# Attention outputs multiplied by reciprocals on GpSimd for every chunk instead of the last one only

## The edit

VectorE's function `normalise` becomes `invert`: it only takes the reciprocals of the denominators, and writes them to the SBUF buffer last_inv, not back to the bank. A new `normalise` on GpSimd multiplies o_sb by them a quarter at a time, two quarters ahead of step 5 (or 17) and two ahead of step 7 (or 19) of each group of 26 steps. TensorE waits for two of these multiplies before Oa and for all four before Ob, and VectorE waits, before it writes last_inv again, for the multiplies of the chunk before.

```diff
--- before.py
+++ after.py
@@ -471,6 +471,17 @@
                     pool.wait_ge(added, p * STEPS + i)
                     nc.gpsimd.tensor_tensor(acc, acc, ring[0:rows, i % RING, :], ALU.add).then_inc(added, 1)
 
+            def normalise(done, q, p, name):
+
+                o = o_sb[:, done % 2, q * P:(q + 1) * P]
+                if q == 0:
+                    pool.wait_ge(o_copied, done + 1)
+                if q < 3:
+                    pool.wait_ge(den_inv, 3 * done + q + 1)
+                else:
+                    pool.wait_ge(desk_free, desk_before(p, name) + 1)
+                nc.gpsimd.tensor_tensor(o, o, last_inv[:, q * P:(q + 1) * P], ALU.mult).then_inc(o_norm, 1)
+
             def weights_low(k, q):
 
                 n, high, low = (0, wq_high, wq_low) if k == "Q" else (1, wk_high, wk_low)
@@ -478,8 +489,11 @@
                 nc.gpsimd.tensor_tensor(w_lo_qk[n][:, :, :], w_qkv[n][:, :, :], w_hi_qk[n][:, :, :].bitcast(F32),
                                         ALU.subtract).then_inc(low, 1)
 
-            def window(p, last=False):
+            def window(p, first=False, last=False):
                 for i in range(STEPS - (UNADDED if last else 0)):
+                    if i % 2 == 1 and i >= 3:
+                        for c, q in quarters_at((i - 3) // 2, first):
+                            normalise(p * CHUNKS + c - 1, q, p, "D3'" if c == 0 else f"D{c - 1}")
                     for k in "KQ":
                         if i == LOW_AT[k] and not last:
                             weights_low(k, p + 1)
@@ -515,18 +529,12 @@
                 pool.wait_ge(ctx_high, kt + 1)
                 nc.gpsimd.tensor_tensor(ctx_lo[:, kt, :], ctxT[:, kt, :], ctx_hi[:, kt, :].bitcast(F32),
                                         ALU.subtract).then_inc(ctx_split, 1)
-            window(0)
+            window(0, first=True)
             for p in range(1, PAIRS - 1):
                 window(p)
             window(PAIRS - 1, last=True)
-            pool.wait_ge(o_copied, PAIRS * CHUNKS)
             for q in range(4):
-                o = o_sb[:, (CHUNKS - 1) % 2, q * P:(q + 1) * P]
-                if q < 3:
-                    pool.wait_ge(den_inv, 4 * (PAIRS * CHUNKS - 1) + q + 1)
-                else:
-                    pool.wait_ge(desk_free, desk_before(PAIRS, "D3'") + 1)
-                nc.gpsimd.tensor_tensor(o, o, last_inv[:, q * P:(q + 1) * P], ALU.mult).then_inc(o_norm, 1)
+                normalise(PAIRS * CHUNKS - 1, q, PAIRS, "D3'")
 
             for c in range(1, CHUNKS, 2):
                 xc = xn2[:, 4 * c:4 * c + 4, :]
@@ -881,26 +889,15 @@
                     dve.wait_ge(w_split, n + 1)
                     nc.vector.tensor_tensor(lo, desk[:, 0:w], hi.bitcast(F32), ALU.subtract).then_inc(desk_free, 1)
 
-            def invert_last(q):
-
-                cols = slice(q * P, (q + 1) * P)
-                if q == 0:
-                    dve.wait_ge(desk_full, desk_before(PAIRS, "D3'") + 1)
-                op = nc.vector.reciprocal(last_inv[:, cols], desk[:, cols])
-                op.then_inc(den_inv, 1) if q < 3 else op.then_inc(desk_free, 1)
-
-            def normalise(done, q, p, name):
+            def invert(done, q, p, name):
 
                 cols = slice(q * P, (q + 1) * P)
                 if q == 0:
                     dve.wait_ge(desk_full, desk_before(p, name) + 1)
-                    dve.wait_ge(o_copied, done + 1)
-                nc.vector.reciprocal(desk[:, cols], desk[:, cols]).then_inc(den_inv, 1)
-                dve.wait_ge(den_inv, done * 4 + (q + 1))
-                o = o_sb[:, int(name[1]) % 2, cols]
-                op = nc.vector.tensor_tensor(o, o, desk[:, cols], ALU.mult)
-                if q == 3:
-                    op.then_inc(desk_free, 1)
+                    if done:
+                        dve.wait_ge(o_norm, 4 * done)
+                op = nc.vector.reciprocal(last_inv[:, cols], desk[:, cols])
+                op.then_inc(den_inv, 1) if q < 3 else op.then_inc(desk_free, 1)
 
             def quantise_weights(step):
 
@@ -989,10 +986,10 @@
                 for d in range(STEPS // 2):
                     units, quarters = units_of_two(d, last), quarters_at(d, first)
 
-                    def normalise_one():
+                    def invert_one():
                         if quarters:
                             c, q = quarters.pop(0)
-                            normalise(p * CHUNKS + (c - 1), q, p, "D3'" if c == 0 else f"D{c - 1}")
+                            invert(p * CHUNKS + (c - 1), q, p, "D3'" if c == 0 else f"D{c - 1}")
 
                     second = quarters and quarters[0][1] > 0
                     for chunk, n in units[:1]:
@@ -1000,16 +997,16 @@
                     if held:
                         desk_piece(*held)
                     if second:
-                        normalise_one()
+                        invert_one()
                     for chunk, n in units[1:3]:
                         unit_max(p * CHUNKS + chunk, n, False)
                     if 2 * d in order:
                         desk_piece(p, order[2 * d], 1 - b)
-                    normalise_one()
+                    invert_one()
                     for chunk, n in units[3:]:
                         unit_max(p * CHUNKS + chunk, n, False)
                     if not second:
-                        normalise_one()
+                        invert_one()
                     held = (p, order[2 * d + 1], 1 - b) if 2 * d + 1 in order else None
                     for i in (2 * d, 2 * d + 1):
                         if last and i in WEIGHTS_AT:
@@ -1026,7 +1023,7 @@
                 window(p, p % 2)
             window(PAIRS - 1, 1, last=True)
             for q in range(4):
-                invert_last(q)
+                invert(PAIRS * CHUNKS - 1, q, PAIRS, "D3'")
             for name in OUT3[1:]:
                 desk_piece(PAIRS, name, 0)
                 if name[0] == "O":
@@ -1257,6 +1254,8 @@
                     n = int(name[2])
                     if not name.endswith("'"):
                         pe.wait_ge(wo_in, p * 16 + 16)
+                    done = (p - 1) * CHUNKS + 3 if name.endswith("'") else p * CHUNKS + n
+                    pe.wait_ge(o_norm, 4 * done + 2 * ("ab".index(name[1]) + 1))
                 if k == "T":
                     pe.wait_ge(nm_ready, p * CHUNKS + ((n or CHUNKS) + 1))
                 if k == "W":
@@ -1449,7 +1448,7 @@
             desk_piece(PAIRS, "D3'", 0)
             for u in range(2):
 
-                pe.wait_ge(o_norm, 2 * u + 2)
+                pe.wait_ge(o_norm, 4 * (PAIRS * CHUNKS - 1) + 2 * u + 2)
                 for j in range(2):
                     tok, at = (2 * u + j) * P, u * CHUNK + j * M
                     last = mm(mb[:, at:at + M], o_sb[:, (CHUNKS - 1) % 2, tok:tok + P], w_o[:, :])
```

## What the kernel has to compute

```python
def block(q, k, v, Wq, Wk, Wv, Wo):            # q: layernorm(x), 2048 x 256; k = v: context, 1601 x 256
    Q = jnp.einsum('bsm,hmd->bhsd', q, Wq)     # 16 heads of 64
    K = jnp.einsum('bsm,hmd->bhsd', k, Wk)
    V = jnp.einsum('bsm,hmd->bhsd', v, Wv)
    A = jax.nn.softmax(jnp.einsum('bhsd,bhtd->bhst', Q, K) / 8.0, axis=-1)
    O = jnp.einsum('bhst,bhtd->bhsd', A, V)
    return jnp.transpose(O, (0, 2, 1, 3)).reshape(B, S, H * D) @ Wo
x = x + jnp.tanh(g_xattn[0]) * block(layernorm(x), ctx, ctx, Wq, Wk, Wv, Wo)
x = x + jnp.tanh(g_ffn[0]) * quantised_gated_ffn(layernorm(x))    # 256 -> 768 -> 256
```

## Where the time went without the edit

| | before |
|---|---|
| median of 3 runs | 1390.65 us (1389.42 to 1394.08) |
| profiled execution, its own time | 1388.88 us |
| its span | 1386.7 us |
| PE busy | 1289.9 us, 93% |
| DVE busy | 946.9 us, 68% |
| POOL busy | 983.2 us, 71% |
| ACT busy | 616.2 us, 44% |
| in one full window, 546 to 692 us | PE 143.97, DVE 98.19, ACT 65.37, POOL 117.16 us busy, granted clock 1.00 |
| chain that ended last | PE 63%, DVE 30% of the span; of it DVE desk L898 8%, DVE o_sb L901 3% |
| PE mb idle behind DVE mx L840, whole span | 26.0 us in 27 waits |

### One profiled run, no edit

How to read it: one execution, slowest core, us unless ns; L and a number is a source line. 1 busy time by engine, 2 the same in 40 slices (tenths; PEclk the granted TensorE clock), 3 DMA queues, 4 the chain that set the end, 5 groups by cost and what they waited for, 6 DMA issues and landing times.

```text
span 1386.7 us, 18201 instructions
## 1 busy us (share of the span) xinstructions
PE 1289.9 (93%) x7172; PEld 707.1 (51%) x7172; DVE 946.9 (68%) x1255; ACT 616.2 (44%) x769; POOL 983.2 (71%) x449
## 2 busy tenths in 40 slices
PE   6999999999999999999999999999999888899459
PEld 4555545554555455555555455455454343467338
DVE  5666667666766677666766676666766886677982
ACT  5444444444444444444444444444444334346860
POOL 6377787778787887788778877887878677601440
PEclk8999999999999999999999999999999999999769
DMA  4000000000000000000000000000001000000001
GB/s 124 8 5 1 1 12 5 1 1 11 7 1 1 2 16 1 2 1 16 1 1 1 16 1 1 1 12 5 1 2 46 5 1 1 2 23 1 0 0 61
DMA packets 24433, 13.69 MB, mean 10 GB/s; under 512 B 13978, under 2 KB 24092, under 8 KB 24348
## 3 DMA queue, kind: packets, MB, share of 16 engines
q1 hardware_dynamic: 24348, 12.53, 3.2%
HBM read 10.29 MB, written 2.10 MB: 9 GB/s over the span
## 4 chain that ended last, share of the span: by engine, by line
PE 63%; DVE 30%; ACT 3%; issue 2%; SPq 1%; DMA 0%; POOLq 0%; POOL 0%; DVEq 0%
PE scores L1209 19%; PE desk L1209 16%; PE ob L1209 16%; DVE mx L840 12%; PE mb L1209 11%; DVE desk L898 8%; DVE o_sb L901 3%; DVE lanes L1039 1%; DVE xacc L874 1%; PE desk L1290 1%; DVE gate L1128 0%; DVE w_nat L923 0%; DMA w_q<-in_L_xattn_Wq 0%; ACT scores L776 0%; ACT gate L782 0%
## 5 line engine op out<-in xcount | busy, mean ns | idle before, releaser
L472 POOL TENSOR_TENSOR psum_p<-psum_p,ring 128x1024 f32<-128x1024 f32 (+1 forms) x350 | 834.1, 2383 | 151.9 <-ACT ring L682 118.2
L840 DVE TENSOR_REDUCE mx<-mb 128x2 f32<-128x804 f32 (+1 forms) x502 | 498.5, 993 | 289.2 <-PE mb L1209 289.1
L682 ACT ACTIVATE ring<-scores 128x1024 f32<-128x1024 f32 (+1 forms) x416 | 403.8, 1022 | 389.2 <-PE scores L1209 388.8
L1209 PE MATMUL ob<-ring,v_pair 128*64 128x512 f32 (+1 forms) x1664 | 405.6, 606 | 0.1
L1209 PE MATMUL mb<-k_hi,q_hi 64*128 64x402 f32 (+1 forms) x1004 | 216.7, 427 | 34.9 <-DVE mx L840 26.0
L1209 PEld LDWEIGHTS mb<-k_hi,q_hi 64*128 64x128 f32 x1004 | 94.5, 184 | 259.7 <-DVE mx L840 163.7
L1209 PEld LDWEIGHTS ob<-ring,v_pair 128*64 128x64 f32 (+1 forms) x1664 | 103.3, 136 | 176.4 <-issue 144.2
L1209 PE MATMUL scores<-q_hi,d_hi 64*128 64x512 f32 (+1 forms) x832 | 165.4, 393 | 0.0
L1209 PE MATMUL scores<-q_hi,d_lo 64*128 64x512 f32 (+1 forms) x832 | 164.7, 391 | 0.0
L1209 PE MATMUL scores<-q_lo,d_hi 64*128 64x512 f32 (+1 forms) x832 | 164.4, 390 | 0.0
L468 POOL TENSOR_TENSOR psum_p<-ring 128x1024 f32<-128x1024 f32 x32 | 75.7, 2367 | 95.2 <-issue 71.0
(11 more groups left out here) (216 smaller groups left out, 1176.5 us busy)
## 6 DMA issues: line engine op xcount, KB each, us to landing
xacc<-in_x SPq DMA_DIRECT2D x4, 512.0 KB, 6.5
v_pair<-in_ctx SPq DMA_DIRECT2D x2, 768.0 KB
out<-xacc SPq DMA_DIRECT2D x3, 512.0 KB, 2.9
w_k<-in_L_xattn_Wk SPq DMA_DIRECT2D x16, 64.0 KB, 2.0
w_q<-in_L_xattn_Wq SPq DMA_DIRECT2D x16, 64.0 KB, 2.1
w_v<-in_L_xattn_Wv SPq DMA_DIRECT2D x16, 64.0 KB, 2.1
w_o<-in_L_xattn_Wo SPq DMA_DIRECT2D x8, 128.0 KB, 2.1
shift<-nmT SPq DMA_DIRECT2D x64, 2.0 KB
```

The lines of the kernel that those rows point to most:

```text
L472: nc.gpsimd.tensor_tensor(acc, acc, ring[0:rows, i % RING, :], ALU.add).then_inc(added, 1)
L682: nc.scalar.activation(ring[0:rows, i % RING, :], sc[i % 2][0:rows, :], ACT.Exp, scale=SCALE)\
L840: nc.vector.tensor_reduce(mx[:, :, j, u], bank[:, :, 0:MPIECES[u][1]], AX.X, ALU.max)\
L1209: return nc.tensor.matmul(out_, lhsT, rhs, start=start, stop=stop, skip_group_check=onto)
```

## Measured

Run time went down by 1.5%.

The changed kernel took 1369.99 us (median of 4 runs, 1369.53 to 1371.82) against 1390.04 us for the kernel before on the same chip. The ratio is 0.9853, with a 95% interval of 0.9831 to 0.9875: 20 us, or 1.5%, faster. The forecast was 1387 us with a range of 1378 to 1397.

What follows compares the result with a forecast made beforehand. VectorE's maxima stand between TensorE's matmuls, with TensorE soon the limit again. TensorE's 0.4 us per chunk, less waits on GpSimd, left full windows near zero; the last window gave some 3 us: 1387 us, range 1378 to 1397.

Steps and rivals of the forecast that it cites:

- What bounds the kernel: Full windows: VectorE's maximum stands between TensorE's matmuls into mb; TensorE, busy 143.97 of 146 us, can't use most time freed.
- What TensorE can use, 0.4 us per chunk: TensorE's gain from VectorE's freed multiplies before its own work limits again: about 0.4 us per chunk, 12 us over 31.
- a load into mb stands 0.55 us behind the maximum: While a chunk is normalised: TensorE's next load into mb comes 0.55 us behind VectorE's maximum, and VectorE has no gap.
- the reciprocals shorten from 0.96 to 0.85 us: VectorE's reciprocals, written to SBUF, should shorten from 0.96 to about 0.85 us, since four take 3.39 us.
- What GpSimd takes back, 1.7 us per window: TensorE's waits for GpSimd's multiplies before both output projections leave a pair's chunks +0.2, +0.1, +0.2, -0.6 us, near zero.
- The last window, 3 us: In the last window, where VectorE also quantises weights and is waited for more, the change gives some 3 us.
- The way to the other side: GpSimd's adds stretch beside the multiplies; both halves of most chunks wait 0.5 us more: some 15 us lost, 1402 us.

## Review

### Why the prediction was wrong

**The main cause of the gain.** TensorE puts blocks of scores into one PSUM bank, mb, and VectorE takes their maxima out of it; TensorE waits for each maximum before its next matmul into mb. In the kernel before, VectorE also multiplied each quarter of a chunk's outputs (0.289 us, 124 times, 35.9 us) between two such maxima. The change takes the multiplies out of that place. With one 0.288 us multiply put back there and all else kept, a full window (one pair of heads, four chunks of queries) took 143.04 us, against 143.14 before and 140.96 with the change. The measured gain is 20 us: 14.5 of them in the first seven windows by the traces, 10 to 15 by the kernel that had the change in those windows only.

**Which steps failed.** Two terms of the sum were mis-sized, and together they hid the gain. The prediction let TensorE use 0.4 us per chunk of the time freed, and it was 0.64, some 6.5 us over 27 chunks. It let GpSimd's multiplies take back 1.7 us per window, and they took 0.40, some 9 us over seven windows. So it had the full windows near zero, where 14.5 us came out.

**What bounds the kernel: right.** The prediction said that VectorE stands between TensorE's matmuls, and that TensorE has its own work to issue and can use only part of the time freed. The 27 chunks of the full windows freed 31.2 us of multiplies (108 of 0.289), and 14.5 us came out. Where a chunk is normalised, VectorE is no longer in the chain of waits from the denominators to the first projection.

**What TensorE can use, 0.4 us per chunk: too small.** The kernel without GpSimd's multiplies shows this term by itself: 17.4 us over 27 chunks (963.17 less 945.80), 0.64 us per chunk; from the denominators to the first projection it took 8.50 us there and 9.15 before. The forecast gave no working for its 0.4. The rows before the change hold two parts. TensorE's two matmuls into mb start 0.17 and 0.26 us late (0.40 and 0.49 us behind a group of scores, where 0.23 is the step), which makes 0.43. And when they are late, the next group starts 0.38 us after them (568.36 to 568.74 before); when they are on time, 0.28 us after them (561.29 to 561.57 now). That is twice 0.10 us more, and the estimate of 0.4 is short by about that. Why a late pair costs the 0.10 stays open.

Two readings of rows were off as well, without weight in the sum. The prediction said that a load into mb stands 0.55 us behind the maximum; the row's 0.55 us is the idle time of the weight loads before it, and the load starts 0.05 us after the maximum ends (606.44 and 606.39). And it said that the reciprocals shorten from 0.96 to 0.85 us; 3.39 us for four is their step. The rows themselves take 0.93 us in the mean, and two of them start 0.86 us apart.

**What GpSimd takes back, 1.7 us per window: four times too much.** The prediction let GpSimd's multiplies eat the whole of the gain: +0.2, +0.1 and +0.2 us were left for three chunks and -0.6 for the last, so that a pair of heads came out near zero. With and without the multiplies, a window took 140.96 and 140.56 us: the cost is 0.40 us, all of it in the last chunk. The waits were where they were forecast, in front of the first projection (0.2 us) and in front of the second where no value projection lies between (0.5 us against the kernel without multiplies), but they were mis-sized. The first costs the chunk nothing: by TensorE's next matmul into mb less than 0.1 us of it is left. The second was forecast at 1.0 us. A pair of multiplies delays the adds by 0.83 us, and 1.1 was assumed from 0.456 us each with a gap; the adds step by 2.43 to 2.47 us, and 2.49 was taken. Over the adds and four multiplies that end in front of the second projection this makes 15.1 us from the denominators forecast and 14.3 us measured. Those 0.8 us are most of the 1.0. The last chunk of a window really gained 0.26 us, and the others 0.57 to 0.67.

**The last window, 3 us: direction right, size off.** By the traces it gained 6.6 us up to its third copy and lost 3.7 us in its last chunk; by the timed runs it is worth about 8 us together with what follows. In its last chunk TensorE waits for GpSimd's multiplies before both projections, and the prediction had no term for this. At full clock that chunk took 30.45 us with GpSimd's multiplies (in the kernel with the spare VectorE multiply) and 27.89 without them, so they cost 2.6 us; in the profiled execution of the change it took 31.94 us, and the granted clock was 0.92 in it, so a part of it was at the half level of 1.2 GHz. How the rest of the last window divides between VectorE's time and the clock stays open: the same code took 118.54 and 122.33 us in its first three chunks in two executions, and 111.94 with the change.

**The way to the other side** was that GpSimd's adds stretch beside the multiplies, for 15 us lost. In the full windows they did not: two adds between the multiplies take 4.87 us together, and two adds in the kernel before 4.88 to 4.91.

### What to carry to other kernels

Where two engines hand one buffer back and forth, ask which of them is waited for, and how far the other can follow. Here, in a full window, 10.9 us more of VectorE cost 10.8 us, and 4.5 us less brought 2.2, or 2.6 where GpSimd did not hold TensorE up; after that TensorE's own work is the limit. When two chains are forecast to end within 0.6 us of each other, take each step's length from rows that are back to back, for a difference of 0.1 us a step decides the sign. A wait that is forecast in front of one matmul isn't yet lost time: look whether the engine has caught up by its next wait, as it had here behind the first projection. And look where an operation's operands lie before one of them is moved from PSUM to SBUF beside a busy GpSimd: that alone took this kernel from 1389.75 to 1483.21 us.

### What the runs showed of the hardware

- A VectorE multiply of 128x128 float32 takes 286 to 290 ns with one operand in PSUM and the other in SBUF, also beside GpSimd's adds. With both in SBUF it takes 291 to 2318 ns, 998 in the mean, beside GpSimd's adds over SBUF, and the wait doesn't show as idle time: it is inside the row's duration.
- The reciprocal of 128x128 out of PSUM takes about as long into SBUF (934 to 951 ns in the mean) as into PSUM (959). What gets shorter is the step to the next operation: two reciprocals into SBUF take 1.77 us together, where a reciprocal with its dependent multiply took 1.20 us a quarter.
- Two GpSimd multiplies of 0.46 us back to back take 0.87 to 0.89 us and delay the next add by 0.83 us: their rows overlap a little, so the sum of busy time overstates the cost.
